# A 15th split tile, a shared reduction, a halved last subtraction and an early start of the MLP in a CIN kernel

**Profiler page.** One profiled execution on the slowest core, in us unless ns is written; L12 is line 12 of the kernel. 1 busy time (PEld: TensorE's weight loads), 2 busy tenths in 40 slices (PEclk: granted clock), 3 DMA queues, 4 the chain that ended last, 5 costly groups with the idle time before them and its releaser, 6 DMA issues.

```text
span 1986.9 us, 27215 instructions
## 1 busy us (share of the span) xinstructions
PE 1966.5 (99%) x7096; PEld 1336.0 (67%) x7096; DVE 1912.3 (96%) x976; ACT 1720.4 (87%) x3220; POOL 1503.9 (76%) x891
## 2 busy tenths in 40 slices
PE   7999999999999999999999999999999999999999
PEld 3667667667667677676676676676676676676664
DVE  5999999999999999999999999999999999999982
ACT  4898898898898898988988988988988988988972
POOL 4687787787787787787787787787887887877850
PEclk9999999999999999999999999999999999999999
DMA  7554544554544544544544544544544545545520
GB/s 258 181 185 177 199 176 178 195 174 179 201 172 174 209 172 172 209 173 172 206 175 174 206 174 174 205 174 175 205 173 177 196 177 181 188 178 188 190 77 0
DMA packets 103105, 355.08 MB, mean 179 GB/s; under 512 B 23537, under 2 KB 64529, under 8 KB 78898
## 3 DMA queue, kind: packets, MB, share of 16 engines
q1 hardware_dynamic: 93842, 344.90, 46.2%
q0 software_dynamic: 8192, 8.40, 2.7%
q10 hardware_dynamic: 1056, 1.59, 0.2%
HBM read 313.25 MB, written 16.78 MB: 166 GB/s over the span
## 4 chain that ended last, share of the span: by engine, by line
PE 98%; ACT 1%; DMA 1%; POOL 0%; issue 0%; DVE 0%; SPq 0%; POOLq 0%; DVEq 0%; ACTq 0%
PE acc L649 95%; PE acc L638 1%; PE h_a L742 1%; PE acc L742 1%; PE h_b L742 1%; ACT high L762 0%; DMA front<-x_twice 0%; ACT acc L806 0%; POOL low L357 0%; DMA gath<-in_tables,rows_sb 0%; ACT h_b L780 0%; DMA ids_sb<-in_ids 0%; ACT h_a L797 0%; PE acc L644 0%; DMA x_twice<-gath 0%
## 5 line engine op out<-in xcount | busy, mean ns | idle before, releaser
L357 POOL TENSOR_TENSOR low<-cut,high 128x1024 fp32r<-128x1024 f32 x504 | 1198.1, 2407 | 362.8 <-DVE low L573 303.1
L762 ACT ACTIVATE high<-cut 128x2048 fp32r<-128x2048 f32 x378 | 720.3, 1923 | 58.7 <-PE acc L649 47.6
L649 PE MATMUL acc<-whole,w_sb 128*128 128x512 f32 x1512 | 679.2, 592 | 0.0
L649 PE MATMUL acc<-high,w_high 128*128 128x512 f32 x1512 | 495.8, 409 | 3.1 <-ACT high L762 3.1
L649 PEld LDWEIGHTS acc<-whole,w_sb 128*128 128x128 f32 x1512 | 285.9, 189 | 286.5 <-issue 271.2
L649 PE MATMUL acc<-high,w_low 128*128 128x512 f32 x1512 | 468.7, 391 | 0.0
L649 PE MATMUL acc<-low,w_high 128*128 128x512 f32 x1512 | 458.7, 425 | 1.4 <-POOL low L357 1.4
L649 PEld LDWEIGHTS acc<-low,w_high 128*128 128x128 f32 x1512 | 284.1, 188 | 114.0 <-issue 47.4
L649 PEld LDWEIGHTS acc<-high,w_high 128*128 128x128 f32 x1512 | 284.8, 188 | 91.7 <-issue 31.1
L649 PEld LDWEIGHTS acc<-high,w_low 128*128 128x128 f32 x1512 | 284.4, 188 | 62.6
L345 POOL DMA_INDIRECT gath<-in_tables,rows_sb x256 | 254.0, 992 | 69.8 <-issue 60.7
(11 more groups left out here) (64 smaller groups left out, 1421.2 us busy)
## 6 DMA issues: line engine op xcount, KB each, us to landing
front<-x_twice SPq DMA_DIRECT2D x126, 1024.0 KB, 5.4
back<-x_twice SPq DMA_DIRECT2D x63, 2048.0 KB, 9.0
x<-x_twice SPq DMA_DIRECT2D x63, 512.0 KB, 3.8
x_twice<-gath SPq DMA_DIRECT2D x126, 128.0 KB, 1.7
squares_parts<-squares_high SPq DMA_DIRECT2D x504, 32.0 KB
squares_parts<-squares_low SPq DMA_DIRECT2D x252, 32.0 KB
gath<-in_tables,rows_sb POOLq DMA_INDIRECT x256, 5.9
front<-x_twice SPq DMA_DIRECT2D x4, 512.0 KB, 6.9
```

The source lines that it names most:

```text
L357: op = pool.tensor_tensor(l[:, e, :], made(c, unit)[:, e, :], h[:, e, :].bitcast(f32), ALU.subtract)
L649: last = pe.matmul(acc[:, cols], w, x[:, cols], start=start, stop=stop)
L762: act.activation(h[:, 0:n, :], made(c, unit)[:, 0:n, :], ACT.Copy).then_inc(high_made, 1)
```

**Timings so far.**

| what | before |
|---|---|
| time, median of 3 runs | 1988.37 us |
| profiled execution: its time, its span | 1988.56 us, 1986.9 us |
| TensorE (PE) busy | 1966.5 us, 99% |
| VectorE (DVE) busy | 1912.3 us, 96% |
| ScalarE (ACT) busy | 1720.4 us, 87% |
| GpSimd (POOL) busy | 1503.9 us, 76% |
| chain that ended last | PE 98%, of it 95% in the matmuls of line 649 |
| granted TensorE clock | 0.998 of full speed |

**Computes.**

```python
e = jnp.stack([tbl_f[ids[:, f]] for f in range(32)], axis=1)      # [1024, 32, 64]
# layer 0: h = x0 = e; layer 1: h = first half of layer 0's outputs
z = jnp.einsum('bhd,bmd->bhmd', h, x0).reshape(batch, H * M, dim)
out = relu(jnp.einsum('bcd,oc->bod', z, W[i]) + b[i][None, :, None])   # 128 outputs
# layer 0: 64 outputs go on as h, 64 are kept; layer 1: 128 are kept; all kept are summed over dim
h = jnp.concatenate([summed, dense_ctx], axis=1)                  # [1024, 208]
h = relu(h @ W_top1 + b_top1)                                     # 512
h = relu(h @ W_top2 + b_top2)                                     # 256
y = h @ W_top3                                                    # 1
```

**Modification.** Unit `("a", 0)` of layer 1, whole before, gets one split tile: ScalarE makes its high, GpSimd its low, between the low of `("b", 2)` and the gathers. Of the sum over layer 1's output VectorE keeps 13 of 16 rows, and ScalarE takes 3 by small ReLUs with an accumulator, ahead of its large one. VectorE's low of `("l0", 0)`, the last operation of its step, is made in two operations. The rings of high and low buffers get new sizes, ScalarE's sums of layer 0 and TensorE's passes a new order. One low pass of layer 0 at the start is made inside layer 1 of chunk 1, and two groups of the MLP's first layer are computed ahead of the last layer 1.

```diff
-L1_USES = [("b", 0), ("a", 0), ("b", 1), ("b", 3), ("b", 2), ("a", 1), ("a", 2), ("a", 3)]
-POOL_LOWS = {("b", 0): 2, ("b", 1): 2, ("b", 2): 2, ("l0", 1): 2}
+L1_USES = [("b", 0), ("b", 1), ("b", 3), ("b", 2), ("a", 0), ("a", 1), ("a", 2), ("a", 3)]
+POOL_LOWS = {("b", 0): 2, ("b", 1): 2, ("b", 2): 2, ("a", 0): 1, ("l0", 1): 2}
 DVE_LOWS = {("a", 1): 1, ("a", 2): 2, ("a", 3): 1, ("l0", 0): 2}
+ONE_BY_ONE = [("l0", 0)]
+TOP_EARLY = 2
+DVE_SUMS = 13
-PARTS = 3
-SINGLES = 2
+HIGHS, LOWS = 3, 2
+HIGH_ONES, LOW_ONES = 3, 2
...
# GpSimd, step
                 low_part(c, ("b", 2))
+                low_part(c, ("a", 0))
                 if exists(after(ahead(c))):
                     gather(after(ahead(c)))
...
# VectorE, low_part
-                dve.tensor_tensor(l[:, 0:n, :], made(c, unit)[:, 0:n, :], h[:, 0:n, :].bitcast(f32),
-                                  ALU.subtract).then_inc(dve_low_made, 1)
+                width = 1 if unit in ONE_BY_ONE else n
+                for e in range(0, n, width):
+                    op = dve.tensor_tensor(l[:, e:e + width, :], made(c, unit)[:, e:e + width, :],
+                                           h[:, e:e + width, :].bitcast(f32), ALU.subtract)
+                op.then_inc(dve_low_made, 1)
...
# VectorE, sums1
-                dve.tensor_reduce(feats1[:, bass.ds(number(c) * CHUNK, CHUNK)],
-                                  acc1[:, :].rearrange("p (b d) -> p b d", d=DIM),
+                dve.tensor_reduce(feats1[:, bass.ds(number(c) * CHUNK, DVE_SUMS)],
+                                  acc1[:, 0:DVE_SUMS * DIM].rearrange("p (b d) -> p b d", d=DIM),
                                   mybir.AxisListType.X, ALU.add).then_inc(summed1, 1)
...
# TensorE, layer0 and layer1
                 high_use(c, ("l0", 1), acc0)
-                low_use(c, ("l0", 1), acc0, stop=True)
+                if not (isinstance(c[0], int) and c == (1, 0)):
+                    low_use(c, ("l0", 1), acc0, stop=True)
...
                 high_use(c, ("b", 0), acc1, start=True)
+                if is_one(c):
+                    low_use((1, 0), ("l0", 1), acc0, stop=True)
                 high_use(c, ("b", 1), acc1)
                 low_use(c, ("b", 0), acc1)
-                whole_use(c, ("a", 0))
+                high_use(c, ("a", 0), acc1)
                 high_use(c, ("b", 2), acc1)
                 low_use(c, ("b", 1), acc1)
                 high_use(c, ("a", 1), acc1)
                 whole_use(c, ("b", 3))
                 low_use(c, ("b", 2), acc1)
+                low_use(c, ("a", 0), acc1)
                 low_use(c, ("a", 1), acc1)
                 high_use(c, ("a", 2), acc1)
+                low_use(c, ("a", 2), acc1)
                 high_use(c, ("a", 3), acc1)
-                low_use(c, ("a", 2), acc1)
                 low_use(c, ("a", 3), acc1, stop=True)
...
# TensorE, step (top(lo, hi) computes the MLP's groups lo to hi; the rest follow the last step)
+                if isinstance(c[0], int) and number(c) == CHUNKS - 1:
+                    pe.wait_ge(top_w_in, 16 * 8)
+                    pe.wait_ge(acc0_free, CHUNKS)
+                    pe.wait_ge(h_a_ready, CHUNKS - 1)
+                    pe.wait_ge(summed1, CHUNKS // HALVES)
+                    top(0, TOP_EARLY)
                 layer1(c)
...
# ScalarE, relu_out1
-                act.activation(acc1[:, :], acc1[:, :], ACT.Relu, bias=b1_sb[:, 0:1]).then_inc(relu1_made, 1)
+                for b in range(DVE_SUMS, CHUNK):
+                    cols = acc1[:, b * DIM:(b + 1) * DIM]
+                    act.activation(cols, cols, ACT.Relu, bias=b1_sb[:, 0:1],
+                                   accum_out=feats1[:, bass.ds(number(c) * CHUNK + b, 1)])
+                n = DVE_SUMS * DIM
+                act.activation(acc1[:, 0:n], acc1[:, 0:n], ACT.Relu, bias=b1_sb[:, 0:1]).then_inc(relu1_made, 1)
...
# ScalarE, step
                 high_part(c, ("b", 2))
+                high_part(c, ("a", 0))
                 if exists(after(c)):
                     sums0(after(c), 0, CHUNK // 2)
                 high_part(c, ("a", 1))
-                if exists(after(c)):
-                    sums0(after(c), CHUNK // 2, CHUNK)
                 high_part(c, ("a", 2))
                 if exists(ahead(c)):
                     lift(ahead(c))
                 high_part(c, ("a", 3))
+                if exists(after(c)):
+                    sums0(after(c), CHUNK // 2, CHUNK)
                 if exists(after(c)):
                     spread_b(after(c))
```

More of the change, by code:

```diff
@@ L81, in dlrm_tower @@
         cut = [sb(f"cut{r}", [128, PAIR, COLS]) for r in range(RING_CUT)]
[L82 to L85, removed]
+        high = [sb(f"high{r}", [128, PAIR, COLS], f32r) for r in range(HIGHS)]
+        low = [sb(f"low{r}", [128, PAIR, COLS], f32r) for r in range(LOWS)]
+        high_one = [sb(f"high_one{r}", [128, 1, COLS], f32r) for r in range(HIGH_ONES)]
+        low_one = [sb(f"low_one{r}", [128, 1, COLS], f32r) for r in range(LOW_ONES)]
         squares = cut[RING_CUT - 1][0:FIELDS, 1, :]
@@ L121, in dlrm_tower @@
         acc1 = ps("acc1", [128, COLS])
-        acc_top = [t[:, n * BANK:(n + 1) * BANK] for t in (h_a, h_b, acc0) for n in range(BANKS)]
+        acc_top = [t[:, n * BANK:(n + 1) * BANK] for t in (acc0, h_a, h_b) for n in range(BANKS)]
         TOPS = len(acc_top)
@@ L251, in made, with high_of, low_of @@
             return whole[place(whole_units, RING_WHOLE, c, unit)[0]]
-        def parts(c, unit):
+        def high_of(c, unit):
             if SPLIT[unit] == PAIR:
[L255 to L258, removed]
+                r, last = place(cut_units, HIGHS, c, unit)
+                return high[r], last
+            r, last = place(single_units, HIGH_ONES, c, unit)
+            return high_one[r], last
+        def low_of(c, unit):
+            if SPLIT[unit] == PAIR:
+                r, last = place(cut_units, LOWS, c, unit)
+                return low[r], last
+            r, last = place(single_units, LOW_ONES, c, unit)
+            return low_one[r], last
         def cut_weights(unit):
@@ L350, in low_part @@
             def low_part(c, unit):
-                h, l, last = parts(c, unit)
+                h, _ = high_of(c, unit)
+                l, last = low_of(c, unit)
                 if last:
@@ L659, in high_use @@
                 n = SPLIT[unit]
-                high_p, _, _ = parts(c, unit)
+                high_p, _ = high_of(c, unit)
                 pe.wait_ge(high_made, count(split_units, c, unit))
@@ L670, in low_use @@
                 n = SPLIT[unit]
-                _, low_p, _ = parts(c, unit)
+                low_p, _ = low_of(c, unit)
                 if unit in POOL_LOWS:
@@ L720, in _, with top @@
             layer0((1, 0))
-            def step(c):
+            def top(lo_n, hi_n):
+                for n, (_, operands, _, _, m) in list(enumerate(top_groups()))[lo_n:hi_n]:
+                    if n == TOP1_GROUPS // HALVES:
+                        pe.wait_ge(summed1, CHUNKS)
+                    if n >= TOPS:
+                        pe.wait_ge(top_free, n - TOPS + 1)
+                    for width, lo, hi in ((TOP2_GROUPS // HALVES, 0, TOP1_GROUPS), (1, TOP1_GROUPS, LAYER2_END)):
+                        if n >= hi and (n - hi) % width == 0 and (n - hi) // width < HALVES:
+                            pe.wait_ge(top_free, lo + ((n - hi) // width + 1) * (hi - lo) // HALVES)
+                    for i, (w, x) in enumerate(operands):
+                        last = pe.matmul(acc_top[n % TOPS][0:m, :], w, x, start=i == 0, stop=i == len(operands) - 1)
+                    last.then_inc(top_ready, 1)
+            def step(c):
+                if isinstance(c[0], int) and number(c) == CHUNKS - 1:
[4 more added lines that the diff above has]
+                    top(0, TOP_EARLY)
                 layer1(c)
@@ L727, in _ @@
             steps(pe, step)
[L729 to L743, removed]
+            top(TOP_EARLY, TOP_GROUPS)
         @block.scalar
@@ L756, in high_part @@
             def high_part(c, unit):
-                h, _, last = parts(c, unit)
+                h, last = high_of(c, unit)
                 if last:
@@ L873, in step, with top @@
                     spread_a(after(c))
+            def top(lo, hi):
+                for n, (to, _, func, bias, m) in list(enumerate(top_groups()))[lo:hi]:
+                    act.wait_ge(top_ready, n + 1)
+                    if bias is None:
+                        act.activation(to, acc_top[n % TOPS][0:m, :], func).then_inc(top_free, 1)
+                    else:
+                        act.activation(to, acc_top[n % TOPS][0:m, :], func, bias=bias).then_inc(top_free, 1)
             steps(act, step)
+            act.wait_ge(top_w_in, 16 * 8)
+            act.wait_ge(unit_made, count(pairs, (CHUNKS // 2 - 1, 1), ("b", 3)))
+            top(0, TOP_EARLY)
             relu_out1((CHUNKS // 2 - 1, 1))
[L877 to L883, removed]
+            top(TOP_EARLY, TOP_GROUPS)
```

**Predicted.** TensorE and VectorE bound a step together before, VectorE after the change. Steps 13 us, tail about 3 us and start at most 1 us sum to 16 to 17 us less: 1971.5 us, range 1963 to 1980 us.

**Effect.** Change in run time: -0.44%.

The changed kernel took 1979.41 us (median of 4 runs, 1978.82 to 1980.44) against 1989.37 us before (median of 4 runs): ratio 0.9956, 95% interval 0.9944 to 0.9968. It is faster by 9 to 10 us (the ratio gives 8.8 us, the medians differ by 10.0 us), where 17 us were forecast.

A forecast was written before the change was run, and what follows sets the result against it.

The forecast's parts named there:

- TensorE needs 0.35 us less a step: TensorE's matmuls in each step: a split tile takes 1.37 us against 1.72 us whole, so a step needs 29.6 us.
- VectorE becomes the bound, at about 29.76 us: Steady-state steps: VectorE's step falls from 29.9 to about 29.76 us and sets the step; TensorE's remaining 0.15 us becomes waiting.
- GpSimd (79% busy) gets one low of 2.4 us ... both still fit in a step: Each step: GpSimd's new 2.4 us low and about 1.8 us of new work on ScalarE (90% busy) still fit.
- The forecast gain of 13 us in the steps: Steady state: 0.21 us less in each of some 62 steps, 13 us in all.
- The halved low costs VectorE 0.07 us: VectorE's step: two slots of 1.13 us instead of one of about 2.2 us, 0.07 us more.
- The tail gains about 3 us: Kernel's end: two early MLP groups, 3.4 us of matmuls, fill TensorE's 3.1 us wait for ScalarE; about 3 us gained.
- The longer ReLU as the way to a slower kernel: Before VectorE's reduction: ReLU of 1.09 becomes about 1.8 us; 0.7 us delay every step gives about 2010 us; slower, chance 0.09.

**Why the forecast had the direction right and the size wrong.**

**Main cause.** The kernel gained 9 to 10 us and not 17, because GpSimd's four gathers, pushed 2.4 us later by the new low in front of them, fell into VectorE's lows and stood there until the running operation was over. A gather took 0.95 us before and 1.9 us in more than half of the cases after; GpSimd came late to layer 0's second low, and in 20 of 59 steps VectorE waited about 0.45 us for it. With the gathers taken off GpSimd the step fell from 29.87 to 29.70 us and the kernel took 1968.1 us; with unblocked fills of 5.06 us in their place the step was 29.70 us too, and the kernel took 1970.0 us. So the blocking cost 0.17 us in each of some 60 steps, about 10 us, of which 8.8 us are seen as VectorE's waits.

Point by point:

- **TensorE needs 0.35 us less a step.** This was not measured by itself, and nothing spoke against it: the step without the blocking was 29.70 us, 0.27 us below the 29.97 us of before, and VectorE was then as full as TensorE.
- **VectorE becomes the bound, at about 29.76 us.** Without gathers on GpSimd the step is slightly lower, 29.70 us, and VectorE is busy for 399.9 of 400 us; TensorE's records are as full (400.0 us), so these runs do not show which of the two sets it. In the changed kernel neither does in every step: in 20 of 59 VectorE waits for GpSimd.
- **"GpSimd (79% busy) gets one low of 2.4 us ... both still fit in a step."** This is the step that failed. It added busy times, and asked neither what stands behind the new low nor what VectorE does by then. GpSimd went from 79% to 94%, of which the low is 8 points; the gathers are most of the rest. Its slack ahead of layer 0's second low was 4.9 us a step before; the low took 2.4 us, the stretched gathers another 2.2 us, and the 0.5 us left was an average, short in every third step. The forecast gain of 13 us in the steps came out at about 5 us.
- **The halved low costs VectorE 0.07 us.** The price was about right (2.27 us for the two operations against 2.21 us for the one) and the benefit was missed. The halving gives a gather a place to get through in the middle of 2.2 us: with the low in one operation the last gather took 3.03 us instead of 1.97, every step had VectorE waiting, and the kernel took 1987.8 us, as before the change. So the two-operation low is worth about 8 us here; without it the steps were longer than before (30.02 against 29.97 us), and that used up the 4 us gained in the tail.
- **The tail gains about 3 us.** The stretch from the reduction for chunk 60 to the end became 4 us shorter; TensorE's wait ahead of the last layer 1 fell from 3.10 to 0.38 us.
- **The longer ReLU as the way to a slower kernel.** It took 1.8 us, as estimated, but did not reach VectorE: in the view of waits VectorE's reduction never waited for it between 120 and 1890 us, and a step of 29.70 us was reached with it in place.

**What to carry to other kernels.**

That an engine's busy times add up to less than a step does not show that new work fits: look at what the new work pushes later, and at what the neighbouring engine does in that stretch. If GpSimd's gathers must share time with VectorE operations that block them, the length of the single VectorE operation is what a gather waits for, so a cut in two can pay although it costs VectorE time. The sign to look for in a profile is a group whose mean length grows by half while its work is unchanged (992 to 1485 ns here).

**What the runs showed of the hardware.**

- An indirect gather issued inside a VectorE subtraction of two SBUF tiles ended about 0.9 us after that operation (0.88 to 0.93 us in all 177 cases of the changed kernel), whether it had stood 0.1, 0.9 or 2.1 us. VectorE's operations beside it kept their length (1.21 and 2.28 us).
- A GpSimd subtraction and a VectorE subtraction that meet stretch each other. In the tail of the changed kernel they do: VectorE's, issued while one of GpSimd's ran (until 1937.51), took 3.07 us in place of 1.21 us, GpSimd's next 3.32 us in place of 2.4 us, and VectorE's next 4.43 us in place of 2.28 us. Each ended 1.1 to 2.2 us, about its own length, after the operation of the other engine that it had met:

```profile
1935.56 3.07 DVE L588 TENSOR_TENSOR low_one<-whole,high_one 128x1024 fp32r<-128x1024 f32 x1
...
1937.51 3.32 POOL L368 TENSOR_TENSOR low_one<-whole,high_one 128x1024 fp32r<-128x1024 f32 x1
...
1938.55 4.43 DVE L588 TENSOR_TENSOR low<-cut,high 128x2048 fp32r<-128x2048 f32 x1
```
